# A graph and expert kernel: divided loads, other order in the node-table stage, ScalarE evicts three of four banks

## What was changed

The load of 127 rows becomes loads of 112 and 15, the load of 53 rows becomes 48 and 5. ScalarE evicts banks 0 to 2 and VectorE bank 3; `y_left` and `y_right` count accordingly. The statistics are parted into `spread` and `moments`; those of the second group of nodes run ahead of the tile loop. The root weights are loaded after tile 7 and split at tiles 13 and 14. The scans of the counts (`count_ahead`, `count_behind`) are spread over other tiles, and what follows them runs one tile earlier.

```diff
+            LEFT = NY - 1
+            EVEN_L = FULL_L // 16 * 16
                         if b == NT:
-                            sp.dma_start(xs[0:LAST, NT - 1, :], x[(NT - 1) * P:N, :]).then_inc(x_loaded[g], 16)
+                            for n, m in ((0, LAST // 16 * 16), (LAST // 16 * 16, LAST)):
+                                sp.dma_start(xs[n:m, NT - 1, :], x[(NT - 1) * P + n:(NT - 1) * P + m, :]).then_inc(x_loaded[g], 16)
...
                         for t, i in ((run_dst_i, dst), (run_typ_i, typ)):
-                            sp.dma_start(t[0:FULL_L, :], i[0:FULL_L * ET].rearrange("(p e) -> p e", e=ET)).then_inc(runs_loaded, 16)
+                            for f, b in ((0, EVEN_L), (EVEN_L, FULL_L)):
+                                sp.dma_start(t[f:b, :], i[f * ET:b * ET].rearrange("(p e) -> p e", e=ET)).then_inc(runs_loaded, 16)
...
-                    sp.dma_start(wroot32[:], a["L0_gnn_W_root"].rearrange("(c k) o -> k c o", k=P)
-                                 ).then_inc(wg_loaded[NY], 16)
                     load_x(1)
...
-                        for evicted, h in ((y_left, 0), (y_right, 1)):
-                            sp.wait_ge(evicted, 2 * t + 2)
+                        for h in range(2):
+                            sp.wait_ge(y_left, LEFT * t + 2 + h)
+                            if h == 1:
+                                sp.wait_ge(y_right, t + 1)
...
+                        if t == 7:
+                            sp.dma_start(wroot32[:], a["L0_gnn_W_root"].rearrange("(c k) o -> k c o", k=P)
+                                         ).then_inc(wg_loaded[NY], 16)
-                        if t == 20:
+                        if t == 19:
                             bounce_counts()
...
 ScalarE:
-                    for q in range(NY + 1):
+                    for q in range(NY):
                         weight_hi(q)
...
-                        if t == 8:
+                        if t == 10:
                             root(3)
                         if t + 2 < NT:
                             normalize(t + 2)
+                        evict(t, 2)
+                        if t == 13:
+                            weight_hi(NY)
...
 VectorE:
-                    statistics(0)
+                    spread(0)
+                    moments(0)
                     shifts(0)
                     turned_lo(0)
-                    for q in range(NY + 1):
+                    for q in range(NY):
                         weight_lo(q)
+                    spread(1)
+                    moments(1)
                     dve.wait_ge(consts_ready, 9)
                     for t in range(NT):
                         if t + 1 < NT:
                             turned_lo(t + 1)
                         wait_from_first(dve, y_stored[t % 2], 32 * (t // 2))
-                        evict(t, 2)
                         evict(t, 3)
                         if t == 0:
-                            statistics(1)
                             shifts(1)
...
-                        if t == 16:
+                        if t == 15:
                             keep_carried()
                             add_carried(ahead, 0, at_first)
+                        if t == 16:
+                            add_carried(behind, 1, at_last)
...
-                        if t == 20:
+                        if t == 19:
                             own_counts()
+                        if t == 21:
+                            split_counts()
                         if t == 22:
-                            split_counts()
-                        if t == 23:
                             weights()
```

More of the change, by code:

```diff
@@ L145, in build @@
             TAIL_L = E - FULL_L * ET
+            EVEN_L = FULL_L // 16 * 16
+            assert 0 < EVEN_L < FULL_L
             wroot32 = sb("wroot32", [P, KC, D], F32, s2)
@@ L283, in _ @@
                             load_x(3)
-                        if t == 20:
+                        if t == 7:
+                            sp.dma_start(wroot32[:], a["L0_gnn_W_root"].rearrange("(c k) o -> k c o", k=P)
+                                         ).then_inc(wg_loaded[NY], 16)
+                        if t == 19:
                             bounce_counts()
                     for q in range(NY):
-                        sp.wait_ge((y_left, y_right)[q // 2], 2 * (NT - 1) + q % 2 + 1)
+                        sp.wait_ge(y_right if q == NY - 1 else y_left, NT if q == NY - 1 else LEFT * (NT - 1) + q + 1)
                         sp.dma_start(y_last[:, 2 * q * D:2 * (q + 1) * D],
@@ L321, in _ @@
                     pool.wait_ge(bias_loaded, 16)
-                    pool.wait_ge(y_left, 4)
+                    pool.wait_ge(y_left, LEFT + 2)
                     for t in range(NT):
@@ L339, in product @@
                         o = p_y[q][:, :]
-                        wait_from_first(pe, (y_left, y_right)[q // 2], 2 * t + (q % 2 - 1))
+                        wait_from_first(pe, y_right if q == NY - 1 else y_left, t if q == NY - 1 else LEFT * (t - 1) + q + 1)
                         terms = [(xp, wp, c) for c in range(KC) for xp, wp in ((0, wgh), (0, wgl), (1, wgh))]
@@ L387, in _ @@
                             pair_columns((tile_h,), tile_made)
-                        if t == 15:
+                        if t == 14:
                             pe.wait_ge(tile_kept, 1)
@@ L393, in _ @@
                                       ).then_inc(carried_made, 1)
-                        if t == 18:
+                        if t == 17:
                             pe.wait_ge(carried_kept, 1)
@@ L397, in _ @@
                             pe.transpose(p_edge[:, 0:nr], raw[:], ident[0:nr, 0:nr]).then_inc(par_turned, 1)
-                        if t == 22:
+                        if t == 21:
                             pe.wait_ge(par_kept, 1)
@@ L460, in _, with spread @@
                     V = nc.vector
-                    def statistics(g):
+                    def spread(g):
                         f, b = X_GROUPS[g]
-                        dve.wait_ge(x_loaded[g], 16 if b < NT else 32)
+                        dve.wait_ge(x_loaded[g], 16 if b < NT else 48)
                         for t in range(f, b):
@@ L467, in statistics, with moments @@
                         link(dve, ins)
+                    def moments(g):
+                        f, b = X_GROUPS[g]
                         for t in range(f, b):
@@ L558, in run_marks @@
                     def run_marks():
-                        dve.wait_ge(runs_loaded, 64)
+                        dve.wait_ge(runs_loaded, 96)
                         V.memset(same[:, 0:1], 0.0)
@@ L647, in _ @@
                         if t == 2:
-                            statistics(2)
+                            spread(2)
+                            moments(2)
                         if t == 3:
@@ L656, in _ @@
                             find_begins()
+                            count_ahead(range(0, 1))
                         if t == 6:
@@ L660, in _ @@
                             carry_masks()
-                            statistics(3)
+                            count_ahead(range(1, 4))
                         if t == 8:
-                            shifts(3)
-                            count_ahead(range(0, 2))
+                            spread(3)
                         if t == 9:
                             keep_blocks()
-                            count_ahead(range(2, 4))
+                            moments(3)
+                            count_ahead(range(4, 5))
@@ L668, in _ @@
                         if t == 10:
-                            count_ahead(range(4, 7))
+                            shifts(3)
+                            count_ahead(range(5, R))
                         if t == 11:
                             keep_dst()
-                            count_ahead(range(7, R))
-                            count_behind(range(0, 1))
+                            count_behind(range(0, 3))
                         if t == 12:
-                            count_behind(range(1, 4))
+                            count_behind(range(3, 7))
@@ L676, in _ @@
                         if t == 13:
                             keep_tiles()
-                            count_behind(range(4, 6))
+                            count_behind(range(7, R))
+                            ends_counts()
                         if t == 14:
-                            count_behind(range(6, R))
-                            ends_counts()
-                        if t == 16:
+                            weight_lo(NY)
+                        if t == 15:
                             keep_carried()
@@ L684, in _ @@
                             add_carried(ahead, 0, at_first)
+                        if t == 16:
+                            add_carried(behind, 1, at_last)
                         if t == 17:
-                            add_carried(behind, 1, at_last)
```

(3 more changed lines are left out.)

## What the kernel has to compute

```python
edge_index = jnp.stack([src, dst])
x = x + _L0_gnn_ref(_layernorm(x), W, W_root, bias, edge_index, edge_type_8)
x = x + _L0_ffn_ref(_layernorm(x)[None], ...)[0]

# inside _L0_gnn_ref: n nodes, r types
seg = dst * r + edge_type
sums = segment_sum(x[src], seg, n * r)
cnt = segment_sum(ones_like(src), seg, n * r)
mean = (sums / maximum(cnt, 1.0)[:, None]).reshape(n, r, fin)
out = einsum('nri,rio->no', mean, W) + x @ W_root + bias
```

## The kernel as it stood

| | before |
|---|---|
| median of 3 runs (lowest to highest) | 1085.95 us (1085.07 to 1086.53) |
| profiled execution: its own time | 1088.94 us |
| profiled execution: span | 1087.2 us |
| mean granted TensorE clock, share of full | 0.841 |
| PE busy in the span | 839.4 us (77%) |
| DVE busy in the span | 710.5 us (65%) |
| ACT busy in the span | 391.8 us (36%) |
| POOL busy in the span | 529.5 us (49%) |

### Its profile

One profiled execution on the slowest core, in us unless ns is written; L12 is line 12 of the kernel. 1 busy time (PEld: TensorE's weight loads), 2 busy tenths in 40 slices (PEclk: granted clock), 3 DMA queues, 4 the chain that ended last, 5 costly groups with the idle time before them and its releaser, 6 DMA issues. The chain is left out here.

```text
span 1087.2 us, 21248 instructions
## 1 busy us (share of the span) xinstructions
PE 839.4 (77%) x5567; PEld 566.6 (52%) x5567; DVE 710.5 (65%) x1867; ACT 391.8 (36%) x1074; POOL 529.5 (49%) x555
## 2 busy tenths in 40 slices
PE   4799996776677666767666754935999997999994
PEld 1344443554344333444434432924887785887782
DVE  4598765776666666667665656693666664666662
ACT  4133331112112122122210000753776674777662
POOL 1300004777777777777777773001444443444442
PEclk9899998897766778686787686556999998999997
DMA  7544444555545455555553334611332331333331
GB/s 224 179 194 184 184 189 132 145 151 143 156 143 152 146 153 146 151 152 152 147 154 108 107 107 143 222 31 59 52 52 47 51 52 31 51 51 48 50 52 21
DMA packets 71754, 128.14 MB, mean 118 GB/s; under 512 B 14182, under 2 KB 46718, under 8 KB 71518
## 3 DMA queue, kind: packets, MB, share of 16 engines
q0 software_dynamic: 29520, 66.19, 25.3%
q1 hardware_dynamic: 27454, 42.96, 11.2%
q10 hardware_dynamic: 14672, 17.63, 5.1%
HBM read 86.80 MB, written 39.94 MB: 117 GB/s over the span
## 5 line engine op out<-in xcount | busy, mean ns | idle before, releaser
L767 POOL DMA_INDIRECT gathered<-y_table,row_idx x391 | 371.1, 949 | 258.0 <-POOLq L229 139.1
L822 PE MATMUL p_sum<-gathered,hot_w 128*128 x830 | 316.7, 528 | 157.5 <-SPq L758 152.1
L822 PEld LDWEIGHTS p_sum<-gathered,hot_w 128*128 128x128 f32 x830 | 192.7, 256 | 276.1 <-issue 249.5
L846 DVE TENSOR_TENSOR acc<-p_sum,acc 128x256 f32 x415 | 175.8, 424 | 165.1 <-PE p_sum L822 160.2
L1338 PE MATMUL p_h<-xe_h,w1h 128*128 128x128 f16 x896 | 175.8, 221 | 10.7 <-issue 6.8
L1338 PE MATMUL p_h<-xe_l,w1h 128*128 128x128 f16 x896 | 175.8, 221 | 0.0
L1338 PE MATMUL p_h<-xe_h,w1l 128*128 128x128 f16 x896 | 175.7, 221 | 0.0
L1349 PE MATMUL p_y<-w,h_h 128*128 x448 | 172.3, 385 | 2.7 <-DVE h_l L1413 2.7
L1247 POOL DMA_INDIRECT rows<-xn_table,read_now x56 | 55.1, 984 | 230.7 <-DMA out<-y,add_now 103.4
L1299 ACT ACTIVATE h<-p_h,params 128x128 f32<-128x128 f32 x448 | 128.2, 369 | 98.9 <-PE p_h L1338 98.9
L832 DVE TENSOR_SCALAR hot_w<-iota_row,dst_rel,weight 128x128 f32<-128x128 f32 x415 | 152.6, 369 | 2.7 <-PEq L229 2.7
(11 more groups left out here) (236 smaller groups left out, 916.6 us busy)
## 6 DMA issues: line engine op xcount, KB each, us to landing
y_table<-ystage SPq DMA_DIRECT2D x48, 512.0 KB, 2.6
x_first<-in_L_ffn_W ACTq DMA_DIRECT2D x64, 256.0 KB, 3.1
gathered<-y_table,row_idx POOLq DMA_INDIRECT x391, 2.8
out<-acc SPq DMA_DIRECT2D x5, 640.0 KB
xn_table<-xn SPq DMA_DIRECT2D x5, 640.0 KB, 3.4
wg<-in_L_gnn_W SPq DMA_DIRECT2D x8, 256.0 KB, 6.4
x_in<-in_x SPq DMA_DIRECT2D x3, 640.0 KB, 4.5
w1h<-in_x SPq DMA_DIRECT2D x1, 1280.0 KB
```

What stands on the lines that cost most here:

```text
L767: pool.indirect_dma_start(out=gathered[:, (t + 1) % RING, :], out_offset=None, in_=y_table[:, :], in_offset=bass.IndirectOffsetOnAxis(ap=r ...
L822: pe.matmul(p_sum[p % SUMS][:, 0:D], hot_w[:, p % HOTS, :], gathered[:, ds(need[p % UNROLL] % RING, 1), :].rearrange("p a d -> p (a d)"), ...
L846: V.tensor_tensor(here, p_sum[p % SUMS][:, 0:D], here, ALU.add).then_inc(added, 1)
```

## On the chip

The edit saved 1.1% of the run time.

| | before | after |
|---|---|---|
| median (lowest to highest) | 1086.24 us (1085.07 to 1088.25) | 1074.49 us (1073.87 to 1075.94) |
| profiled execution: its own time | 1088.94 us | 1075.94 us |
| profiled execution: span | 1087.2 us | 1074.2 us |
| first gather starts | 174.9 us | 162.3 us |

The kernel is faster by 11.75 us; the ratio is 0.9892, with a 95% interval of 0.9877 to 0.9908. The median of before here includes a run taken beside the changed kernel.

What follows compares the result with a forecast made beforehand. The prediction took TensorE to bound the node-table stage, which must end before the gathers start. Terms of 8 + 1.7 + 1 = 10.7 us took 1085.95 to about 1075 us; predicted 1075.0, range 1070.5 to 1079.5 us.

Steps and rivals of the forecast that it cites:

- 8 us for the loads: Node-table stage, second tile's stores queued behind 127-row load: dividing loads returns 8 of 8.7 us lost by TensorE.
- 1.7 us for the earlier statistics: Third tile's transposes: 2.21 us stop waiting for late statistics; about 1.7 us back, as shifts still follow an eviction.
- 1 us for the eviction given to ScalarE: Node-table tiles: VectorE gives ScalarE one eviction per tile, TensorE's waits at carried counts shrink; altogether perhaps 1 us.
- The reading in the prediction: SP queue loads: 127 rows are not spread over engines; 112 and 48 divide by sixteen, leaving 15 and 5.
- bound of 8.7 us: TensorE, 40 to 60 us: 56 matmuls where 99 fit, about 8.7 us lost, stop and lower clock included.
- The way to the other side: SP queue: 15- and 5-row remainders hold it, larger stop stays, ScalarE adds short stops; 1087 us, no separate chance.

## Looking back

### Why the prediction was right

The forecast was 1075 us, from 8 us for the loads, 1.7 us for the earlier statistics and 1 us for the eviction given to ScalarE. The kernel took 1074.49 us, and direction and main cause held. That the number came out within half a microsecond is in part luck: the terms added up to 10.7 us, and the stage with the table of nodes, in which they act, became 12.6 us shorter (its end, the first gather, moved from 174.9 to 162.3 us), while the total fell by 11.75 us. In the traces taken, the stretch behind the stage differs by some 4 us from run to run (908.5 to 912.7 us).

The main cause of the 11.75 us are the divided loads. With them alone the kernel before went from 1086.03 to 1076.57 us, 9.46 us less; with the loads whole again and all other edits kept, the changed kernel took 1087.94 us, more than before the change. A load of 127 rows of edges ran on about one DMA engine: while only such loads ran, from 26 to 34 us, the DMA share was 0.07 at 25 GB/s. Two such loads of 198.6 KB need some 16 us at that rate, by estimate; divided, both were through within 4.4 us of their first issue. The stores of the second tile come behind them in the same queue and were held twice: the issues behind the two loads took 4.34 and 7.30 us, so the stores went out at 34.1 us although the tile had been evicted by 29.2 us, and the longer one landed 9.8 us later instead of 5.0. ScalarE may not evict into that staging buffer before, so it stood for 11.91 us, and TensorE, whose next operands ScalarE splits only behind that eviction, for 6.48 us.

That it is the row count, and not the size of the transfer or its parting, is shown by one row: parted into 113 and 14, the kernel took 1087.05 us; into 126 and 1, it took 1074.59 us, as with 112 and 15. The Trainium skill, in DMA: Bandwidth & Descriptors, section "Why a DMA increments its semaphore by 16 and not by 1", says that a transfer from the SP or ScalarE queue is spread over the largest number of engines up to 16 that divides the outermost dimension of both sides, and names 127 partitions as a case for one engine. These runs agree: 127 and 113 rows, both prime, hold the stores, 112 and 126 do not; how many engines moved the 112 or 126 rows no run shows. The load of 53 node rows has no part in it that shows: it stayed divided in the kernel with 113 and 14 rows, which lost the whole gain. The reading in the prediction, that the pieces must be divisible by sixteen, was narrower than the chip.

The loads' term was put at 8 us and measured 9.46 in total time and 9.5 at the first gather (165.3 against 174.9 us). Its bound of 8.7 us was read from a window of 20 us, which held 56 matmuls where 99 fit, and 0.7 us of it was kept back for the pieces of 15 and 5 rows. From TensorE's last transposes ahead of the stop to the next ones behind it took 14.55 us (36.78 to 51.33) before, and 5.40 us (34.35 to 39.75) after, so the stop cost 9.15 us. 6.48 us of that is the stop, most of the rest is the clock: at the granted clock of 0.50, which is the level of 1.2 GHz, the 12 matmuls behind the stop come every 0.43 us instead of 0.216. The small pieces cost nothing that shows: the issue behind them took 0.25 us.

The statistics, which now run before the loop over the tiles, were put at 1.7 us, and the traces show 1.5: added to the divided loads, they took away the wait of 2.21 us at the third tile's transposes whole, but the second tile's transposes came 0.6 us later (18.12 against 17.52 us), and from the third tile to the first gather (163.8 against 165.3 us) TensorE runs 1.5 us ahead of the kernel with divided loads alone. Total time does not resolve this term: the two kernels took 11.60 and 9.46 us less than the kernel before, with intervals that overlap.

The eviction moved from VectorE to ScalarE was put at 1 us and is the weakest step. The rest of the change, the order of the counts with it, does end the stage 1.3 us earlier in the traces, and of the two waits for VectorE at the carried counts (0.35 and 0.28 us before) one of 0.42 us is left. But the total differs by 0.11 us from the kernel that has only divided loads and early statistics, and eviction and order were not tried apart. So in total time this term is neither confirmed nor refuted.

The way to the other side, by which the remainders of 15 and 5 rows would hold the queue as the whole loads did, did not happen: the issue behind the 15 rows took 0.25 us instead of 7.30. ScalarE's third eviction added no stops either that show from 40 to 60 us and from 80 to 100 us, where TensorE is busy all the time.

### What to carry to other kernels

When a stretch of the trace has a DMA share of about one sixteenth (0.07 here) while a load runs, look at the load's row count: a prime number of rows can put the whole transfer on one engine, and cutting off a few rows frees it (one row of 127 was enough here). The price is paid by whatever is queued behind it, here the stores that free a staging buffer, and it appears far from the load, as an eviction that waits for a store. Gains ahead of such a wait were worth nothing here until it was gone: with all other edits and the loads whole, the kernel was 1.9 us slower than before; once the loads were divided, the same edits made the stage 3.0 us shorter in the traces (first gather at 162.3 instead of 165.3 us) and the total some 2 us (11.75 against 9.46 us under the kernel before).

### What the runs showed of the hardware that was not expected

One row more or less in a load, 113 against 112 of 127, changed the kernel's time by 12.6 us (1087.05 against 1074.49 us); 5.5 to 9.5 us had been expected.

A stop costs more than its length. At the end of stops of 6.48, 8.69 and 10.92 us and behind them the granted clock was 0.50 from 45 to 50 us, against 1.00 in the same stretch where there was no stop. The forecast had this in its window, the expectation for 113 rows did not name it. In the kernel before it added about 2.5 us to the 6.48 (12 matmuls at 0.43 instead of 0.216 us each).
